# The lead of GpSimd's gathers over the products that use them, in a two-layer graph attention kernel

## The chip, the cores and the metric

One Trainium2 chip, one of its cores. The metric is the device time of one execution in microseconds. Every run below is of the same program with the same inputs on one core, so there is nothing between cores to wait for.

## The reference

A graph of 3125 nodes with 128 features and 50000 edges goes through two layers of attention with two heads. The edges are sorted by their target `dst`, and the targets are drawn so that low numbers are common (3125 times the square of a uniform number); the sources `src` are random. Cut to what matters, a layer is

```
q, k, v = x @ qw + qb, x @ kw + kb, x @ vw + vb          # each 3125 x 2 x 128
alpha = sum(q[dst] * k[src]) / sqrt(128)                 # one number per edge and head
w = softmax of alpha over the edges with the same dst
h = mean over heads of segment_sum(w * v[src], dst) + x @ sw + sb + x @ lin_w + lin_b
```

and the result is the layer norm of `x + layer2(layer1(x))`. All of it is in float32.

## The kernel before

**Tiling.** The 50000 edges are cut into 391 chunks (`CHUNKS`) of 128, one edge per partition. The nodes are cut into 25 bins (`BINS`) of 128. A *step* is a pair of a chunk and a bin in which the chunk has targets. As the edges are sorted, the steps form a staircase of 391 + 24 = 415, padded to 416 (`STEPS`): the step number of a chunk is the chunk's number plus the number of the bin. So chunk 390 is first used at step 414, and chunk 150 at step 153.

**What a step does.** The keys are not formed. `table` holds, for every node of a bin, the query already multiplied with the key weights, in three bfloat16 parts. For step t TensorE forms the *hot product* (`step_t`, line 772; its three matmuls are line 781): a one-hot matrix of the targets times the bin's table. It gives every edge its target's row, and it signals `t_ready`. VectorE multiplies this row with the gathered row of the edge's source and sums it (`step_alpha`, line 1070, instructions at line 1076), which gives the *alpha* of both heads and signals `alpha_ready`. Alphas are collected in ten blocks of 26 to 48 steps (`SIZES`). After a block its maxima are scanned, and then the chunks' *weighted products* follow one block behind: ScalarE makes the weights (`weigh`, line 591), TensorE multiplies them with the same gathered rows (`step_u`, line 793, signal `u_ready`) and VectorE adds the result to `acc` (`step_add`, line 1107). `slots()` writes out this order; every engine walks it.

**The gathers.** GpSimd (line 452) issues one indirect DMA per chunk. It fetches the 128 source rows of 512 bytes from `x` in layer 0 and from `h_rows`, the written result of layer 0, in layer 1. The rows go to slot c % 98 of the ring `gathered` (`RING` = 98). Ahead of a gather GpSimd waits for up to three things: that the weighted products have released the slot (line 447), that the alphas are no more than `LEAD` = 24 behind (line 449), and that the DMA eight gathers back has landed (line 451). SyncE waits for the gathers' landings in order (line 395) and counts them in `landed`. A hot product waits for that count (line 779), so product t starts only when the chunk of step t is there.

**Start and end of a layer.** In layer 0 GpSimd gathers as soon as `src_e`, the transposed sources, is ready. The other engines prepare first: weights, node tables, step tables. A good part of this preparation lies between the first steps (`late_prepare`, `masks` and `first_hots` on VectorE, lines 1017 to 1055), and until step 22 each step also makes one tile of `table` (`split`, lines 1003 to 1014 on VectorE). One instruction of VectorE makes the one-hots of eight steps (line 1067). After its last step each layer divides by the sums, multiplies with the value weights and adds the skip path. Layer 1 can only gather when all of `h_rows` is written (line 440).

Of the kernel before, what the change touches and what calls it, by code (L numbers as in the profile page):

```python
# [36 lines left out]
STARTS = tuple(int(n) for n in np.cumsum((0,) + SIZES))  # L37
NBLK, BLK, STEPS = len(SIZES), max(SIZES), STARTS[-1]
RING = 98
LEAD = 24  # L40
UN = 4
RB, LOAD_AHEAD = 8, 4
BC = 8
# [41 lines left out]
def program(nc, A, out):  # L85
# [8 lines left out]
    with ctx:  # L94
# [3 lines left out]
        def sem(name):  # L98
            return ctx.enter_context(nc.semaphore(name))
# [160 lines left out]
        S = {n: sem(n) for n in SEMS}  # L260
# [31 lines left out]
        def bins_of(etype, step):  # L292

            _, v = nc.values_load_multi_w_load_instructions(
                bin_i[0:1, step:step + RB], engines=[etype], min_val=0, max_val=BINS - 1,
                skip_runtime_bounds_check_because="a step's bin is step - chunk, within 0..24 by the staircase")
            return v

        def tiles_of(etype, step):

            _, v = nc.values_load_multi_w_load_instructions(
                tile_i[0:1, step:step + RB, :].rearrange("o s v -> o (s v)"), engines=[etype], min_val=0, max_val=CHUNKS,
                skip_runtime_bounds_check_because="a step's tile of nodes, within 0..24 by the staircase, and the number of "
                                                  "chunks up to its own, 1..CHUNKS")
            return [(v[2 * k].with_bounds(min_val=0, max_val=BINS - 1), (v[2 * k + 1] & 511).with_bounds(min_val=1, max_val=CHUNKS)) for k in range(RB)]

        def slots_of(etype, step):

            _, v = nc.values_load_multi_w_load_instructions(  # L309
                slot_i[0:1, step:step + RB], engines=[etype], min_val=0, max_val=RING - 1,  # L310
                skip_runtime_bounds_check_because="a chunk's slot is its number modulo RING")
            return v
# [103 lines left out]
        @block.gpsimd  # L416
        def _(pool):
            def iota(t, step, n, base_step):
                return nc.gpsimd.iota(t, [[step, n]], base=0, channel_multiplier=base_step,
                                      allow_small_or_imprecise_dtypes=True)  # L420
            nc.gpsimd.memset(src_i[:, CT - 1, :], 0).then_inc(S["src_pad"], 1)
            iota(col_f[:, :], 1, P, 0)
            iota(part_f[:, :], 0, 1, 1).then_inc(S["frame_set"], 1)
            nc.gpsimd.memset(dst_i[:, CT - 1, :], PAD_NODE).then_inc(S["pads_set"], 1)
            nc.gpsimd.memset(x_rows[:, BINS - 1, :], 0.0).then_inc(S["pads_set"], 1)

            nc.gpsimd.memset(bias_rows, 0.0).then_inc(S["pads_set"], 1)

            nc.gpsimd.memset(ends[:, :, :], 0.0)
            nc.gpsimd.memset(zeros[:, :], 0.0)  # L430
            iota(chunk_f[:, :], P, CT, 1)
            iota(chunk128[:, :], P * P, CT, P)
            iota(step_f, 1, STEPS, 0)
            iota(step128, P, STEPS, 0)
            iota(part128[:, :], 0, 1, P).then_inc(S["consts_set"], 1)
            nc.gpsimd.memset(gathered[:, :, F:C1], 1.0).then_inc(S["ones_set"], 1)
            for l, rows in enumerate((x_d, h_d)):
                if l == 1:
                    for k in range(2):
                        pool.wait_ge(h_saved[k], 16 * len(range(k, NGR, 2)))  # L440
                    nc.gpsimd.memset(gathered[:, :, F:C1], 1.0).then_inc(S["ones_set"], 1)  # L441
                for c in range(CHUNKS):
                    n = l * CHUNKS + c
                    if l == 0 and c in (0, P):
                        pool.wait_ge(S["prep_copied" if c else "src_e_ready"], 1)
                    if c >= RING:
                        pool.wait_ge(S["u_ready"], l * STEPS + c - RING + SPAN + 1)
                    if c > LEAD:
                        pool.wait_ge(S["alpha_ready"], l * STEPS + c - LEAD)
                    if n >= GQ:  # L450
                        pool.wait_ge(got[n % GQ], 16 * (n // GQ))
                    nc.gpsimd.indirect_dma_start(  # L452
                        out=gathered[:, c % RING, 0:F], out_offset=None, in_=rows[:, :],
                        in_offset=bass.IndirectOffsetOnAxis(ap=src_e[:, c:c + 1], axis=0),
                    ).then_inc(got[n % GQ], 16)
# [847 lines left out]
```

## Time and profile before

| | |
|---|---|
| median of 3 runs | 1171.17 us (1170.23 to 1176.98) |
| profiled execution | 1171.36 us, its span 1169.6 us |
| mean granted clock of TensorE | 0.949 of full speed |
| TensorE matmul busy | 955.7 us, 82% |
| VectorE busy | 970.1 us, 83% |
| ScalarE busy | 843.5 us, 72% |
| GpSimd busy | 754.8 us, 65% |
| mean DMA rate | 75 GB/s |

Busy time is the sum over the span, and no engine's share says by itself what the others wait for. Register, branch, semaphore and DMA-issuing instructions of the other engines are not counted as busy, but a gather of GpSimd is: it is an instruction of its own. "Idle before" is the time in which an engine stood ahead of an instruction, and the releaser is what ended it; "issue" means that nothing in the profile was waited for. Starts are microseconds from the start of the span. Layer 0 runs its steps from 29 us and its last weighted product ends at 562 us; layer 1 gathers from 592.8 us.

### The profile page before, as it was taken

What the parts mean: (1) busy time and instruction counts of PE and PEld (TensorE: products, weight loads), DVE (VectorE), ACT (ScalarE), POOL (GpSimd) and SP (SyncE); (2) the same over time, 40 slices, a digit from 0 to 9 for tenths busy, and PEclk for the clock granted to TensorE, in tenths of its full rate; (3) what the DMA queues carried; (4) which work ended last, traced back from release to release, by engine and by line L of the source; (5) the groups of instructions that cost most, each with busy time, mean ns of one, the idle gap of its engine ahead of it and who ended that gap; (6) DMA issues with size and microseconds to landing.
All of it is one profiled execution on the core that took longest, in us unless ns stands there. A gap on an engine that the chain in (4) does not pass through costs nothing. (4 is left out here: it accounts for less than half of the span.)

```text
span 1169.6 us, 33819 instructions
## 1 busy us (share of the span) xinstructions
PE 955.7 (82%) x6752; PEld 763.2 (65%) x6752; DVE 970.1 (83%) x5154; ACT 843.5 (72%) x2738; POOL 754.8 (65%) x801
## 2 busy tenths in 40 slices
PE   5778878788888888888876778878888888888886
PEld 4446667566666677777853556666666667676776
DVE  6898888788887878989778686879788878898986
ACT  4566768687878788887355565758787878898766
POOL 7567777777777777740057777777777777777100
PEclk9788999999999998999897898999999999999998
DMA  6222333333333333320033332332333333232001
GB/s 163 57 72 82 90 81 89 81 82 79 80 82 81 81 83 80 80 61 2 29 84 80 80 81 79 82 80 81 81 81 82 85 76 89 73 90 71 12 1 56
DMA packets 51522, 87.15 MB, mean 75 GB/s; under 512 B 16270, under 2 KB 24740, under 8 KB 51332
## 3 DMA queue, kind: packets, MB, share of 16 engines
q0 software_dynamic: 25024, 51.30, 17.7%
q10 hardware_dynamic: 17216, 27.80, 8.8%
q1 hardware_dynamic: 9091, 5.89, 1.7%
q8 instruction: 74, 1.21, 0.4%
q14 instruction: 117, 0.95, 0.3%
HBM read 81.58 MB, written 3.34 MB: 73 GB/s over the span
## 5 line engine op out<-in xcount | busy, mean ns | idle before, releaser
L591 ACT ACTIVATE whot<-apart,below 128x128 f32<-128x128 bf16 x1664 | 562.6, 389 | 116.7 <-PE ps L793 96.0
L793 PE MATMUL ps<-gathered,whot 128*128 x3328 | 553.7, 293 | 39.3 <-DVE acc L1107 14.7
L781 PE MATMUL ps<-table,hot_t 128*128 x2496 | 438.4, 285 | 116.3 <-SPq L396 57.7
L793 PEld LDWEIGHTS ps<-gathered,whot 128*128 128x128 f32 x3328 | 447.0, 196 | 109.2 <-issue 75.4
L1076 DVE SCALAR_TENSOR_TENSOR junk<-ps,gathered 128x129 f32<-128x129 f32 x1664 | 412.4, 285 | 112.1 <-PE ps L781 72.6
L452 POOL DMA_INDIRECT gathered<-in_x,src_e x391 | 376.6, 963 | 133.0 <-issue 56.4
L452 POOL DMA_INDIRECT gathered<-h_rows,src_e x391 | 374.4, 957 | 119.1 <-issue 60.0
L781 PEld LDWEIGHTS ps<-table,hot_t 128*128 128x128 bf16 x2496 | 249.4, 100 | 208.2 <-issue 167.0
L1107 DVE TENSOR_TENSOR acc<-ps,acc 128x258 f32 x832 | 351.3, 422 | 37.7 <-PE ps L793 21.2
L575 ACT ACTIVATE apart<-col_b,ndl_e 128x128 bf16<-128x128 bf16 x742 | 286.8, 387 | 0.4 <-issue 0.3
L1076 DVE DVE_READ_ACCUMULATOR junk<-ps,gathered 128x1 f32 x1664 | 135.3, 81 | 0.0
L1067 DVE TENSOR_SCALAR hot_t<-dl_bc,part_f 128x1024 bf16<-128x1024 bf16 x104 | 50.6, 487 | 0.9 <-issue 0.7
L441 POOL MEMSET gathered<- 128x98 f32 x1 | 0.3, 275 | 78.5 <-DMA h_rows<-table 78.5
L521 ACT COPY a_row<-ps 48x256 f32<-48x256 f32 (+5 forms) x20 | 7.3, 366 | 57.1 <-PE ps L803 53.2
L529 ACT COPY below<-ps 128x96 f32<-128x96 f32 (+5 forms) x20 | 4.5, 227 | 41.7 <-PE ps L824 41.7
L754 PE MATMUL ps<-qk,xT 128*128 128x258 f32 x100 | 33.9, 426 | 0.6 <-ACT xT L638 0.6
L512 ACT CAST table<-ps 128x258 bf16<-128x258 f32 x50 | 18.6, 372 | 19.4 <-PE ps L755 17.8
L1010 DVE TENSOR_TENSOR left<-ps,table 128x258 f32<-128x258 f32 x50 | 21.0, 420 | 10.8 <-ACT table L512 7.2
L893 PEld LDWEIGHTS ps<-wv,gathered 128*128 128x128 f32 x200 | 27.4, 212 | 0.7
L893 PE MATMUL ps<-wv,gathered 128*128 128x128 f32 x200 | 27.6, 295 | 0.0
L515 ACT CAST table<-left 128x258 bf16<-128x258 f32 x50 | 20.4, 408 | 4.0 <-DVE left L1010 3.4
L525 ACT ACTIVATE shrink<-drop 2x1 f32<-2x1 f32 x20 | 4.0, 202 | 25.3 <-DVE drop L1136 25.3
(188 smaller groups left out, 555.7 us busy)
## 6 DMA issues: line engine op xcount, KB each, us to landing
dl_bc<-local_dst_rows ACTq DMA_DIRECT2D x102, 256.0 KB
gathered<-in_x,src_e POOLq DMA_INDIRECT x391
gathered<-h_rows,src_e POOLq DMA_INDIRECT x391
h_rows<-table SPq DMA_DIRECT2D x6, 256.0 KB, 2.3
out<-x_rows SPq DMA_DIRECT2D x6, 256.0 KB
dl_bc<-local_dst_rows SPq DMA_DIRECT2D x2, 256.0 KB
table<-in_L_gnn_q_w ACTq DMA_DIRECT2D x2, 128.0 KB, 3.1
table<-in_L_gnn_k_w ACTq DMA_DIRECT2D x2, 128.0 KB, 4.5
```

The lines of the kernel that those rows point to most:

```text
L452: nc.gpsimd.indirect_dma_start(out=gathered[:, c % RING, 0:F], out_offset=None, in_=rows[:, :], in_offset=bass.IndirectOffsetOnAxis(ap=src ...
L515: nc.scalar.copy(table[:, k - 1, 1, :], left[:, (n - 1) % 2, :]).then_inc(S["part2"], 1)
L575: nc.scalar.activation(apart[:, c % UN, :], col_b[:, :], ACT.Square, bias=ndl_e[:, c:c + 1]).then_inc(S["apart_act"], 1)
L591: last = nc.scalar.activation(whot[:, c % UN, h, :], apart[:, c % UN, :], ACT.Exp, scale=FAR, bias=below[:, j % 2, h, o:o + 1])
L754: nc.tensor.matmul(bank_u[n % NB][:, 0:CW], xT[:, k * P:(k + 1) * P], qk[:, l, :], start=True, stop=False)
L781: last = nc.tensor.matmul(bank_t[n % NB][:, 0:CW], hot_t[:, n // BC % 2, t % BC, :], table[:, bass.ds(b, 1), part, :].rearrange("p o c -> ...
L793: last = nc.tensor.matmul(bank_u[n % NB][:, h * C1:(h + 1) * C1], whot[:, c % UN, h, :], gathered[:, bass.ds(slot, 1), :].rearrange("p o c ...
L893: last = nc.tensor.matmul(o, uT[q % 2][:, h, t * P:(t + 1) * P], wv[:, l, h * F:(h + 1) * F], start=False, stop=(t == k - 1 and h == HEADS ...
L1010: V.tensor_tensor(left[:, n % 2, :], bank_u[n % NB][:, 0:CW], table[:, k, 0, :], ALU.subtract).then_inc(S["left_ready"], 1)
L1067: V.tensor_scalar(hot_t[:, q % 2, :, :].rearrange("p k e -> p (k e)"), dl_bc[:, q % 2, :], part_f[:, 0:1], None, ALU.is_equal).then_inc(S[ ...
L1076: last = V.scalar_tensor_tensor(out=junk[:, t % 2, h, :], in0=bank_t[n % NB][:, h * C1:(h + 1) * C1], scalar=1.0, in1=gathered[:, bass.ds( ...
L1107: V.tensor_tensor(bin_acc, bank_u[n % NB][:, 0:CW], bin_acc, ALU.add).then_inc(S["u_added"], 1)
```

## The change

The wait on alphas ahead of a gather becomes a wait on hot products, and the constant lead of 24 becomes one that grows with the chunk's number: 6 at chunk 0, one more for each four gathers, and 24 from chunk 72 on. The rule has the same form in both layers, as the chunk's number starts anew in each. Gathers with c no larger than the lead have no such wait: 0 to 24 before, 0 to 8 after.

```
-LEAD = 24
+LEAD, LEAD_FIRST, LEAD_RISE = 24, 6, 4
...
-                    if c > LEAD:
-                        pool.wait_ge(S["alpha_ready"], l * STEPS + c - LEAD)
+                    lead = min(LEAD, LEAD_FIRST + c // LEAD_RISE)
+                    if c > lead:
+                        pool.wait_ge(S["t_ready"], l * STEPS + c - lead)
```

Nothing else differs: the same instructions do the same work on every engine, and both other waits of GpSimd stay.

## Rows read from the trace of the kernel before

**Rows 1.** Page, costliest groups: busy, mean ns of one, idle before, releaser.
```profile
...
L452 POOL DMA_INDIRECT gathered<-in_x,src_e x391 | 376.6, 963 | 133.0 <-issue 56.4
...
L1067 DVE TENSOR_SCALAR hot_t<-dl_bc,part_f 128x1024 bf16<-128x1024 bf16 x104 | 50.6, 487 | 0.9 <-issue 0.7
...
```

**Rows 2.** Line 452 until 18.5; timeline of GpSimd: start, duration, idle before, releaser.
```profile
...
L452 POOL DMA_INDIRECT gathered<-in_x,src_e x10: 941/946/1097, 6.2 to 17.7; - x10
...
10.20 0.94 POOL L452 DMA_INDIRECT gathered<-in_x,src_e  x1 [0.30 <-issue]
11.45 0.95 POOL L452 DMA_INDIRECT gathered<-in_x,src_e  x1 [0.30 <-issue]
...
27.79 1.16 POOL L452 DMA_INDIRECT gathered<-in_x,src_e  x1 [0.30 <-issue]
```

**Rows 3.** Line 452, 64 to 513; waits of GpSimd there: us, times, longest.
```profile
...
L452 POOL DMA_INDIRECT gathered<-in_x,src_e x356: 940/945/1305, 64.1 to 512.8; - x178
...
POOL gathered L452 <- DVE junk L1076: 26.2, 86, 0.3
...
```

**Rows 4.** Line 452 in layer 1, 592 to 1086.
```profile
...
L452 POOL DMA_INDIRECT gathered<-h_rows,src_e x391: 940/945/1222, 592.8 to 1085.1; - x196
...
```

**Rows 5.** Waits of TensorE in 64:130, 200:270 and 593:640, in this order.
```profile
...
PE ps L781 <- SPq L396: 1.6, 2, 1.0
...
PE ps L781 <- SPq L396: 6.4, 10, 1.3
...
PE ps L781 <- SPq L396: 10.5, 10, 2.0
...
```

**Rows 6.** Hot products (line 781): 28.8 to 63.5, timeline, and 64 to 205.
```profile
...
L781 PE MATMUL ps<-table,hot_t x36: 273/338/422, 28.9 to 63.0; 128*128 x36
...
60.89 0.83 PE L781 MATMUL ps<-table,hot_t 128*128 x3 [3.95 <-DVE table L1014]
...
62.59 0.85 PE L781 MATMUL ps<-table,hot_t 128*128 x3
...
64.31 0.55 PE L781 MATMUL ps<-table,hot_t 128*128 x3
...
64.00:205.00 141.00, 69.42 (x407) 40.86 (x407) 0.95 0.33 85
...
```

**Rows 7.** Waits of GpSimd in 0:64, and its timeline at gather 34.
```profile
...
POOL gathered L452 <- DVE junk L1076: 13.8, 6, 5.5
...
62.90 0.95 POOL L452 DMA_INDIRECT gathered<-in_x,src_e  x1 [0.57 <-DVE junk L1076]
...
```

**Rows 8.** Timeline of VectorE: a one-hot, and the end of an alpha.
```profile
...
28.04 0.48 DVE L1067 TENSOR_SCALAR hot_t<-dl_bc,part_f 128x1024 bf16<-128x1024 bf16 x1
...
62.55 0.07 DVE L1076 DVE_READ_ACCUMULATOR junk<-ps,gathered 128x1 f32 x1
...
```

**Rows 9.** Timeline near 210: gather 150, and products 152 and 153 in one row.
```profile
...
209.56 0.94 POOL L452 DMA_INDIRECT gathered<-in_x,src_e  x1 [0.30 <-PE ps L793]
...
211.86 0.89 PE L781 MATMUL ps<-table,hot_t 128*128 x6
...
```

**Rows 10.** End of layer 0: gather 390, its product, the last weighted products.
```profile
...
512.80 0.94 POOL L452 DMA_INDIRECT gathered<-in_x,src_e  x1 [0.30 <-issue]
...
521.71 0.50 PE L781 MATMUL ps<-table,hot_t 128*128 x3
...
558.78 3.19 PE L793 MATMUL ps<-gathered,whot 128*128 x20
```

**Rows 11.** End of layer 1: product of gather 390, the last weighted products.
```profile
...
1092.50 0.50 PE L781 MATMUL ps<-table,hot_t 128*128 x3
...
1130.74 2.06 PE L793 MATMUL ps<-gathered,whot 128*128 x13
```

**Rows 12.** Timeline of layer 1: gather 8 and the sixth product.
```profile
...
602.82 0.95 POOL L452 DMA_INDIRECT gathered<-h_rows,src_e  x1 [0.30 <-issue]
...
603.24 0.50 PE L781 MATMUL ps<-table,hot_t 128*128 x3
...
```

## The prediction, made before the changed kernel was run

> **What bounds the kernel now.** I read the costliest groups of the page first: GpSimd issues 391 gathers a layer, each 963 ns of its own time [rows 1]. That GpSimd stands at 65% busy hides what this means; the timeline of its start shows it. Ten gathers start between 6.2 and 17.7, one every 1.25 us where nothing disturbs them (10.20, 11.45): 0.94 us of work and 0.30 us of "issue", in which it waits for nothing [rows 2]. No wait for an alpha stands ahead of these, so 1.25 us is what a gather costs when nothing holds it back. Next comes the same line from 64 us to the end of layer 0: 356 gathers, 64.1 to 512.8, so 355 intervals of 1.264 us; the longest wait on an alpha is 0.3 us, the same as before every gather [rows 3]. GpSimd never stands there. Layer 1 has 390 intervals from 592.8 to 1085.1, 1.262 us each [rows 4]. TensorE's waits show the other side. Its hot products (line 781) wait for SyncE's count of landed gathers for 1.6 us in 64 to 130, 6.4 us in 200 to 270, and 10.5 us in 593 to 640 [rows 5]. In layer 1 the products run close behind the gathers from the outset; in layer 0 they have caught up by 200 us. From there the gather stream sets the pace, with the other engines not far under it.
>
> In layer 0 the gathers have a head start. They begin at 6.2, the first product at 28.9, and up to product 11 the products crawl: 36 matmuls are 12 products, the last at 62.59, held by preparation on VectorE (once for 3.95 us) [rows 6]. GpSimd uses this to run up to 24 alphas ahead. Only there does the present rule hold it, for 13.8 us in six waits, the last before gather 34 at 62.90 [rows 7].
>
> **The change, part by part.**
>
> The smaller lead at the start. Gather c waits for c - lead products, with lead = 6 + c // 4 up to 24. Gathers 0 to 8 have no such wait. Gather 9 (lead 8) needs product 0, which ends near 29.4; before, it started at 17.7 [rows 2, 6]. Gathers 9 to 23 then follow the crawling products. Gather 23 has lead 11 and needs product 11: 62.59 + 0.85 = 63.44 [rows 6]. From release to start I take what the gather at 62.90 shows behind an alpha that ends at 62.62, 0.28 us [rows 7, 8]. So gather 23 starts at 63.7. From there each gather is allowed before GpSimd is free: gather 25 (lead 12) needs product 12, done at 64.9, while GpSimd comes to it at 66.2 [rows 6]. Gather 35 starts 12 intervals later, at 63.7 + 12 x 1.25 = 78.7, or 78.9 at 1.264 us, where it was 64.1 [rows 3]. **The gather stream is 14.5 us later**, from there on. Product 11 itself is not moved: its gather, number 11, goes out near 34.
>
> Does the stream recover? Only if GpSimd stood idle later, and it does not up to 512.80 [rows 3]. Gather 390 starts at 512.80 + 14.5 = 527.3. What hides the delay for a while is the distance of the products. From 64 to 205 one comes every 1.04 us (407 matmuls, three each, in 141 us) [rows 6]. Counted from product 12 at 64.31, that puts the product of chunk 35 near 90, 26 us behind its gather before and 11 us after. The gap closes by 0.21 us a chunk down to 2.7 us [rows 9]: at about chunk 145 before, and at about chunk 75, some 130 us in, after. Late next is then the hot product, and behind it alphas and weighted products.
>
> The end of layer 0. Behind gather 390 lies a tail that no gather bounds. In layer 0 the last weighted product ends at 561.97, 49.2 us behind the gather; in layer 1, bound by gathers throughout, at 1132.80, 47.7 us behind it [rows 10, 11]. The new layer 0 resembles layer 1, so between 0 and 1.5 us is absorbed: 527.3 + 47.7 = 575.0, or 527.3 + 49.2 = 576.5, against 561.97. That is +13.0 to +14.5; I take +13.7, the middle.
>
> Products instead of alphas in the wait. A product ends before its alpha, so a gather is freed about a step earlier, but that pays only where the wait binds, and from gather 24 on it does not: 0. The wait instructions, 16 more in a layer (c from 9 to 24), cost nothing, as the interval is 1.25 us without waits and 1.264 us with up to three [rows 2, 3]. If GpSimd's 0.30 us did not cover them, the difference of 0.014 us for each of 32 is 0.4 us; nothing excludes as much the other way.
>
> Layer 1. Gather 8 goes out at 602.82 with five products done (the sixth starts at 603.24) [rows 12]: 3 ahead, against a permitted 8. The lead never binds: 0.
>
> The preparation itself. Gathers 9 to 34, 26 of them, ran beside it, and 15 will. Could VectorE be quicker without them? Its one-hot at 28.04 started inside the gather of 27.79, and it was the gather that grew, to 1.16 us [rows 2, 8]; over the whole kernel, with gathers going all the time, 104 of these one-hots had 0.9 us of idle time ahead of them in all [rows 1]. I take 0. The bounds: -10.3 us, if each of 11 gathers gone had held VectorE up for its 0.94 us; above, nothing, as no work is added there. The Trainium skill (SBUF — State Buffer, section Who interferes with whom) says that a VectorE instruction in a two-port mode and GpSimd lock each other out for the whole instruction, and that the one issued later waits. By that rule alone the sum could fall to +3.4 us. The rows here show GpSimd paying, off the path in this stretch.
>
> Sum: +13.7 on the profiled execution's 1171.36 us (span 1169.6) gives **1185 us**. The median of the runs, 1171.17, is 0.2 us away.
>
> **Rivals.**
>
> The end of the layer absorbs more. The hot product of gather 390 stands 8.9 us behind it (521.71 against 512.80) [rows 10], while the closest one follows in 2.7 us (209.56 to 212.2) [rows 9]. If the difference, 6.2 us, is all slack, the sum is +8.3 us: 1179.6. Against it: in layer 1 this distance is still 7.4 us [rows 4, 11], though gathers bound it from the start, so most of it is the pace of the other engines and moves along. Chance 0.16.
>
> The preparation runs quicker without gathers beside it (place: 17.7 to 63.4 us, price up to 10.3 us): 1175 to 1181. Against it stand the one-hots above. Chance 0.05.
>
> Not slower: GpSimd makes up for the delay, because 1.264 us is no floor but is set by waits that are late by a little. From 64 to 513 it would need 1.264 - 14.5 / 355 = 1.223 us; at that the result is 1171, and below 1.19 us it is under 1159. Against it: the undisturbed intervals at the start are 1.25 us [rows 2]. The same result has the case that the change is idle, gathers 9 to 23 not being on the way to the end. Chance 0.08, of which 0.03 faster by over 1%.
>
> The lead binds a second time, at gathers 24 to 60, where the margin is 1.3 us at gather 25, or in layer 1 when products are late: each us that GpSimd stands is one at the end, up to some +4: 1189. Only the narrow margin speaks for it. Chance 0.11.
>
> The forecast, +11.7 to +15.5 us: 0.60.
>
> **Numbers.** For this kernel 1% (11.7 us) is about what a measurement can tell from no change. Slower by over 1%: the forecast and the second binding, 0.71, and 0.02 of the absorbing case: 0.73. Within 1%: 0.14 + 0.05 + 0.05 = 0.24. Faster: 0.03. The range leaves out the not-slower case, the preparation case and the far end of the absorbing one: 1177 to 1190.
>
> **What would show it.** Gather 9 of layer 0 starts between 29.5 and 30, gather 23 between 63.5 and 64, and GpSimd's waits before 64 name line 781 and come to some 30 us, where they named line 1076. Gather 35 starts near 78.8, gather 390 near 527, with no wait above 0.3 us between. TensorE's waits for landed gathers begin near 130 us. Layer 1 is unchanged in length and starts 13.7 us later. The prediction is wrong if the intervals of the gathers fall under 1.25 us, if product 11 ends elsewhere than at 63.4, or if layer 0 ends less than 12 us later although gather 390 starts at 527.

## The result, and the profile after

The changed kernel takes 1185.48 us (median of ten runs, 1182.12 to 1188.88) against 1170.92 us for the kernel before (median of ten, 1168.33 to 1176.98). The ratio is 1.012, with a 95% interval of 1.0102 to 1.0138: 14.6 us slower, where 13.7 us were forecast. Its profiled execution has a span of 1183.9 us, 14.3 us more than before.

First the head of the page after: the busy times of the engines, to be read against the table of before.

```profile
span 1183.9 us, 33851 instructions
## 1 busy us (share of the span) xinstructions
PE 965.2 (82%) x6752; PEld 767.4 (65%) x6752; DVE 972.6 (82%) x5154; ACT 844.6 (71%) x2738; POOL 756.7 (64%) x801
```

Nothing is busier by more than 10 us, and GpSimd by 2 us. The 32 instructions more are the 16 waits of each layer. The loss is standing time, and it begins in the timeline of GpSimd in layer 0 (columns: start, duration, what, and in brackets the idle time before with its releaser). The lines are gathers 8, 9, 22, 23, 24 and 35.

```profile
16.46 0.94 POOL L453 DMA_INDIRECT gathered<-in_x,src_e  x1 [0.30 <-issue]
31.72 0.94 POOL L453 DMA_INDIRECT gathered<-in_x,src_e  x1 [14.32 <-PE ps L782]
...
63.16 0.98 POOL L453 DMA_INDIRECT gathered<-in_x,src_e  x1 [4.35 <-PE ps L782]
64.88 0.94 POOL L453 DMA_INDIRECT gathered<-in_x,src_e  x1 [0.74 <-PE ps L782]
66.12 0.94 POOL L453 DMA_INDIRECT gathered<-in_x,src_e  x1 [0.30 <-issue]
...
79.86 0.94 POOL L453 DMA_INDIRECT gathered<-in_x,src_e  x1 [0.30 <-issue]
```

Gather 9 waits for 14 us, and gather 23, released by product 11 (63.75 + 0.85 = 64.60), is the last that waits for more than 0.30 us. Twelve intervals on, gather 35 starts at 79.86, where it was 64.1 [rows 3]. The waits of GpSimd, until 64 us and then from 79 to 529 (us in total, times, longest):

```profile
POOL gathered L453 <- PE ps L782: 29.1, 9, 14.3
POOL gathered L453 <- issue: 4.0, 13, 0.3
...
```

```profile
POOL gathered L453 <- issue: 44.8, 147, 0.3
POOL gathered L453 <- PE ps L794: 26.2, 86, 0.3
POOL gathered L453 <- PE ps L782: 24.7, 81, 0.3
POOL gathered L453 <- DMA gathered<-in_x,src_e: 13.1, 43, 0.3
```

The wait on line 782, 29.1 us, takes the place of the 13.8 us on line 1076 [rows 7], and after that there is nothing above the 0.30 us that stands ahead of every gather, as in [rows 3]. The delay therefore reaches the end of the layer. Gather 390 of layer 0 and the last weighted products, then the first gather of layer 1 and its last weighted products:

```profile
528.55 0.95 POOL L453 DMA_INDIRECT gathered<-in_x,src_e  x1 [0.30 <-issue]
...
572.77 3.34 PE L794 MATMUL ps<-gathered,whot 128*128 x21
...
606.62 0.95 POOL L453 DMA_INDIRECT gathered<-h_rows,src_e  x1 [0.24 <-issue]
...
1143.73 3.46 PE L794 MATMUL ps<-gathered,whot 128*128 x22
```

Gather 390 is 15.7 us later than in [rows 10], the end of layer 0 (576.11) 14.1 us, the first gather of layer 1 13.8 us [rows 4]. Layer 1 from there to its last product takes 540.6 us, and took 540.0 [rows 4, 11].

### The profile page after: what moved, and what is told of

The parts are those of the page before. It is cut to its first block and busy times, and to the rows that moved or that the text cites. A ratio compares the mean times of both kernels' runs of the same rounds, so it can differ in the third digit from the quotient of the medians.

```text
span 1183.9 us, 33851 instructions
## 1 busy us (share of the span) xinstructions
PE 965.2 (82%) x6752; PEld 767.4 (65%) x6752; DVE 972.6 (82%) x5154; ACT 844.6 (71%) x2738; POOL 756.7 (64%) x801
## 5 line engine op out<-in xcount | busy, mean ns | idle before, releaser
L794 PE MATMUL ps<-gathered,whot 128*128 x3328 | 553.7, 293 | 39.2 <-DVE acc L1108 14.6
L782 PE MATMUL ps<-table,hot_t 128*128 x2496 | 442.9, 286 | 122.2 <-SPq L396 60.2
L755 PE MATMUL ps<-qk,xT 128*128 128x258 f32 x100 | 36.6, 454 | 0.6 <-ACT xT L639 0.6
L1088 DVE TENSOR_SCALAR apart<-ncol_b,ndl_e 128x128 bf16<-128x128 bf16 x90 | 22.0, 244 | 0.0
```

Source lines behind the costliest of these rows:

```text
L755: nc.tensor.matmul(bank_u[n % NB][:, 0:CW], xT[:, k * P:(k + 1) * P], qk[:, l, :], start=True, stop=False)
L782: last = nc.tensor.matmul(bank_t[n % NB][:, 0:CW], hot_t[:, n // BC % 2, t % BC, :], table[:, bass.ds(b, 1), part, :].rearrange("p o c -> ...
L794: last = nc.tensor.matmul(bank_u[n % NB][:, h * C1:(h + 1) * C1], whot[:, c % UN, h, :], gathered[:, bass.ds(slot, 1), :].rearrange("p o c ...
L1088: V.tensor_scalar(apart[:, c % UN, :], ncol_b[:, :], ndl_e[:, c:c + 1], None, ALU.not_equal).then_inc(S["apart_dve"], 1)
```

## The experiments

Two explanations were on the table. The one of the prediction: the gathers of layer 0 are a stream that never stands after 64 us, so what counts is how late the stream is once the waits are over, and nothing else. Its rival: a small lead costs by itself, over the first 72 chunks, by the extra waits, or by counting in products. Every experiment is an edit of the kernel before, timed in interleaved runs against it. A loss or gain in us is the difference of the medians: the kernel before took 1170.64 us beside the first four experiments and 1171.57 us beside the other four. Starts are those of the one profiled execution of each kernel.

### One wait alone

```
                         (line 449 stays)
+                    if l == 0 and c == 23:
+                        pool.wait_ge(S["t_ready"], 12)
```

> The kernel before, with one wait more in the whole program: gather 23 of layer 0 also waits for hot product 11. Theory (the gather stream: GpSimd never stands after 64 us, so whatever delays it at gather 23 is passed on to the end of layer 0): gather 23 starts near 63.7, gather 35 near 78.8 instead of 64.1, and the time is that of the changed kernel, +13 to +14.5 us on the kernel before, ratio 1.011 to 1.013. Rival (the loss comes from the small lead as such: few gathers in flight through the whole first hundred chunks, 16 more waits in each layer, or products instead of alphas): one wait costs next to nothing, ratio under 1.004.

Measured: 1182.82 us, ratio 1.0105 (1.008 to 1.013), so 12.2 us slower, just under the 13 to 14.5 us expected. One wait in a program of 782 gathers makes most of the loss, and the interval holds the changed kernel's 1.012. Gathers 22, 23 and 35 in its timeline:

```profile
34.19 1.09 POOL L454 DMA_INDIRECT gathered<-in_x,src_e  x1 [0.30 <-issue]
64.06 0.94 POOL L454 DMA_INDIRECT gathered<-in_x,src_e  x1 [28.78 <-PE ps L783]
...
79.52 0.94 POOL L454 DMA_INDIRECT gathered<-in_x,src_e  x1 [0.30 <-DMA gathered<-in_x,src_e]
```

28.78 us of standing and 15.4 us of delay at gather 35. At gather 390 the delay is 13.7 us (526.49), and the end of layer 0 is 13.1 us later (575.10). The rival had expected a ratio under 1.004, and as the explanation of the loss it falls. The 2.4 us that the changed kernel loses beyond this one are not told from none by the intervals, so a small share of the small lead itself is not excluded.

The companion puts the same kind of wait where the changed kernel has its longest:

```
                         (line 449 stays)
+                    if l == 0 and c == 9:
+                        pool.wait_ge(S["t_ready"], 1)
```

> The kernel before, with one wait more: gather 9 of layer 0 also waits for hot product 0, which is the first and longest wait of the changed kernel (14 us there). Theory (the gather stream): gathers 9 to 28 are some 12 us later, but the kernel before holds gathers 29 to 34 for alphas anyway, until 62.9 us, so the delay is gone by gather 33 to 34 and the time is that of the kernel before: ratio 0.998 to 1.002. Rival (any us that GpSimd stands at the start is a us at the end, or gathers missing beside the preparation matter for themselves): +10 to +12 us, ratio 1.009 or more, or below 0.998 if the preparation gets quicker without them.

Measured: 1170.52 us, ratio 0.9996 (0.9981 to 1.0012). The timeline at gathers 8, 9, 34 and 35:

```profile
16.44 0.94 POOL L454 DMA_INDIRECT gathered<-in_x,src_e  x1 [0.30 <-issue]
30.07 0.94 POOL L454 DMA_INDIRECT gathered<-in_x,src_e  x1 [12.69 <-PE ps L783]
...
63.58 0.94 POOL L454 DMA_INDIRECT gathered<-in_x,src_e  x1 [0.30 <-issue]
64.83 0.94 POOL L454 DMA_INDIRECT gathered<-in_x,src_e  x1 [0.30 <-issue]
```

GpSimd stands 12.69 us and nothing is lost, since the kernel before stood 13.8 us a little later for its alphas [rows 7], and here it no longer does: gather 35 is at 64.83 against 64.1. The pair shows that neither the length nor the number of the waits tells what they cost. What tells it is how late the last gather that is held starts.

### The two halves of the change

```
-                    if c > LEAD:
-                        pool.wait_ge(S["alpha_ready"], l * STEPS + c - LEAD)
+                    lead = min(LEAD, 6 + c // 4)
+                    if c > lead:
+                        pool.wait_ge(S["alpha_ready"], l * STEPS + c - lead)
```

> The changed kernel's rising lead, 6 to 24, but counted in alphas as before. Theory: gather 23 then waits for alpha 11, which ends at 64.9 instead of product 11 at 63.4, and gathers 24 and 25 for alphas 11 and 12 (66.6); the chain ends with gather 28 to 35 following alphas 14 on: gather 35 near 81.4, 2.6 us later than with products. So +15.5 to +17.2 us on the kernel before, ratio 1.013 to 1.015. Rival (products are what costs, for instance because GpSimd reacts to TensorE's signals late): this kernel is quicker than the changed one, ratio under 1.010.

Measured: 1187.05 us, ratio 1.0131 (1.0103 to 1.0158): 16.4 us slower than before by the medians. Gather 35 starts at 82.34, 2.5 us later than with products. Its median is 1.6 us above the changed kernel's, which the intervals don't separate; the sign and the traces agree with the theory. Against the rival that counting in products is what costs, the ratio had to come out under 1.010, and it is clear of that.

```
-                        pool.wait_ge(S["alpha_ready"], l * STEPS + c - LEAD)
+                        pool.wait_ge(S["t_ready"], l * STEPS + c - LEAD)
```

> The other half of the change alone: the lead stays 24, counted in hot products instead of alphas. Theory: the waits before gathers 30 to 34 get shorter, since product 7 ends 6.9 us before its alpha and product 9 6.2 us before; gather 35 waits for product 10 (61.7) and starts at 62.0 instead of 64.1, gather 36 for product 11 (63.7 instead of 65.6). The stream is 1.8 us earlier from there on: -1.2 to -1.8 us, ratio 0.9985 to 0.999, hardly to be told from 1. Rival (products cost): ratio above 1.003.

Measured: 1170.26 us, ratio 0.9992 (0.9976 to 1.0007). The waits for products until 64 us come to 10.5 us, where those for alphas were 13.8. Gather 35 starts at 61.50, 2.6 us earlier than before, but it is not the last to be held. Gathers 35, 36 and 37:

```profile
61.50 0.98 POOL L452 DMA_INDIRECT gathered<-in_x,src_e  x1 [4.11 <-PE ps L781]
63.22 0.95 POOL L452 DMA_INDIRECT gathered<-in_x,src_e  x1 [0.74 <-PE ps L781]
64.94 1.10 POOL L452 DMA_INDIRECT gathered<-in_x,src_e  x1 [0.77 <-PE ps L781]
```

Gather 37 was at 66.88, so the stream is 1.9 us earlier from there, as expected (1.8). A gain of 0.4 us by the medians, 0.9 us by the ratio, is less than the interval can tell from none. Its upper end leaves counting in products at most 0.8 us of cost, so the rising lead is what does the harm.

### A smaller dose, and layer 1 alone

```
-                    if c > LEAD:
-                        pool.wait_ge(S["alpha_ready"], l * STEPS + c - LEAD)
+                    lead = min(LEAD, 12 + c // 4)
+                    if c > lead:
+                        pool.wait_ge(S["t_ready"], l * STEPS + c - lead)
```

> The changed kernel with a lead that starts at 12 instead of 6 (12 + c // 4, up to 24), counted in products. Theory (gather stream), with the products' times of the kernel before: gathers 29 to 33 wait for products 9 to 11 or thereabouts instead of 23, gather 35 starts near 68.7 (64.1 before, 79.9 changed): +4.3 us at the stream, less up to 1.5 at the end of layer 0, so +2.8 to +4.5 us, ratio 1.0025 to 1.004. Rival (what costs is a lead under 24 in the first 72 chunks, in proportion to how much is missing): half to two thirds of the changed kernel's loss, +7 to +9 us, ratio 1.006 to 1.008.

Measured: 1175.47 us, ratio 1.003 (1.0014 to 1.0045), so 3.9 us slower. This is the sharpest test of the two explanations by a number. Summed over the chunks, this kernel's leads are short of 24 by 312 where the changed kernel's are short by 684, nearly half. The loss is about a quarter, where the rival had expected +7 to +9 us. Gather 35 is only 5.1 us late (69.21), and the last to wait is gather 31:

```profile
62.48 0.95 POOL L453 DMA_INDIRECT gathered<-in_x,src_e  x1 [4.18 <-PE ps L782]
64.20 0.95 POOL L453 DMA_INDIRECT gathered<-in_x,src_e  x1 [0.77 <-PE ps L782]
65.46 0.94 POOL L453 DMA_INDIRECT gathered<-in_x,src_e  x1 [0.30 <-issue]
```

The same product 11 releases gather 31 here at 64.20 and gather 23 at 64.88 in the changed kernel: eight gathers further on, so 10 us less of delay.

```
-                    if c > LEAD:
-                        pool.wait_ge(S["alpha_ready"], l * STEPS + c - LEAD)
+                    lead = min(LEAD, 6 + c // 4) if l else LEAD
+                    if c > lead:
+                        pool.wait_ge(S["t_ready" if l else "alpha_ready"], l * STEPS + c - lead)
```

> The change in layer 1 alone; layer 0 keeps 24 alphas. Theory: in layer 1 gathers go out 3 to 4 ahead of the products where 8 and more are permitted, so nothing waits: ratio 0.9985 to 1.0015, and GpSimd has no wait above 0.3 us after 592 us. Rival (the waits for products cost at 16 gathers more, or bind when products are late): layer 1 longer by 1 to 4 us, ratio 1.001 to 1.004.

Measured: 1171.64 us, ratio 0.9997 (0.9979 to 1.0014). In layer 1 GpSimd's longest wait for a product is 0.3 us. The change does nothing there that the interval (-2.5 to +1.6 us) can tell from none.

### Work on GpSimd instead of a wait

```
...
+                    if l == 0 and c >= 36 and c % 4 == 0:
+                        if c > 36:
+                            pool.wait_ge(S["idle_done"], (c - 36) // 4)
+                        nc.gpsimd.memset(idle_tile[:, :], 0.0).then_inc(S["idle_done"], 1)
```

The tile `idle_tile` (128x98) and the semaphore `idle_done` are new too.

> The kernel before with more work on GpSimd in layer 0 alone: from chunk 36 on, one memset of a 128x98 tile that nobody reads ahead of every fourth gather, 89 in all. The lead and its waits are untouched. A memset of this shape took 0.28 us in the kernel before. Theory (GpSimd never stands after 64 us, so its work adds up to the end of layer 0): 89 x 0.27 = 24 us if nothing else is added, less up to 1.5 us at the end: +22 to +40 us (more if each memset and its semaphore cost an issue gap of their own), and the growth of the time equals the growth of the interval of the gathers times their number, within 2 us. Rival (GpSimd at 65% busy has room, the gaps of 0.30 us take the memset in): under +5 us.

Measured: 1176.36 us, ratio 1.0038 (1.0023 to 1.0054), so 4.8 us slower. Expected were +22 to +40 us, more than four times as much; the rival, that the gap of 0.30 us takes the memset in, had said under +5 us, and on the size it was right. The timeline around gathers 39 to 41:

```profile
69.27 0.94 POOL L457 DMA_INDIRECT gathered<-in_x,src_e  x1 [0.30 <-issue]
70.21 0.20 POOL L454 MEMSET idle_tile<- 128x98 f32 x1
70.57 0.95 POOL L457 DMA_INDIRECT gathered<-in_x,src_e  x1 [0.16 <-issue]
71.83 0.95 POOL L457 DMA_INDIRECT gathered<-in_x,src_e  x1 [0.30 <-issue]
```

The memset takes 0.20 us and lies almost whole in the gap ahead of the gather: 69.27 to 70.57 is 1.30 us, 0.05 more than an interval without it. Over the layer (from gather 41 to 390) the stream is 5.7 us longer than in the kernel before, and gather 390 is 5.5 us later, at 518.31. So the growth of the time follows the growth of the stream within 1 us, as expected: 5.5 us of the one, 4.8 us of the other, with no lead or wait of the kernel before touched. What was wrong is that work of GpSimd adds to the stream in full: most of these 0.20 us fit in the gap.

### The other way

```
-                    if c > LEAD:
-                        pool.wait_ge(S["alpha_ready"], l * STEPS + c - LEAD)
+                    if c > 48:
+                        pool.wait_ge(S["alpha_ready"], l * STEPS + c - 48)
```

> The other way: the kernel before with LEAD = 48 alphas instead of 24. Theory: GpSimd never stands in the preparation, gather 35 starts near 50.5 instead of 64.1, 13.6 us earlier, and the wait for the ring's slots just does not bind (its margin at chunk 98 is about 2 us after the shift). If the stream alone set the pace of layer 0, the time would fall by 13.6 us; the other engines are not far behind it (the product of gather 390 stands 8.9 us behind its gather, against 2.7 us at least), so I expect the products to run at their own pace for longer and a gain of 5 to 12 us: ratio 0.990 to 0.996. Rival (the other engines set layer 0's pace from 205 us on as much as the gathers do): no gain, ratio above 0.998; the products of the later chunks then stand far behind their gathers.

Measured: 1160.57 us, ratio 0.9907 (0.9874 to 0.994), so 11 us faster than the kernel before and 25 us faster than the changed one: it beats both. No wait of GpSimd for alphas is longer than 0.3 us, from its first gather on. Gather 35 and gather 390 of layer 0, and the last weighted products:

```profile
52.65 1.10 POOL L452 DMA_INDIRECT gathered<-in_x,src_e  x1 [0.30 <-issue]
...
502.24 0.94 POOL L452 DMA_INDIRECT gathered<-in_x,src_e  x1 [0.30 <-issue]
...
545.83 3.78 PE L793 MATMUL ps<-gathered,whot 128*128 x24
```

Gather 35 is 11.5 us and gather 390 10.6 us earlier than in [rows 3, 10], and the layer ends at 549.61, 12.4 us earlier. The profiled execution is the fastest of the four (1158.50 us). The other engines kept up with the earlier stream, which had been the doubt. It now leaves GpSimd nothing to gain by a lead: it issues without standing from 6.2 us to the end of the layer.

## Why the prediction was right or wrong, point by point

The bound. That the gather stream sets the pace of layer 0 is shown by moving it both ways, by waits and, in the kernel with the memsets, by work. The tail is the time from the start of gather 390 to the end of the last weighted product of layer 0.

| kernel | gather 35, us later | gather 390, us later | tail, us | time, us more |
|---|---|---|---|---|
| 48 alphas | -11.5 | -10.6 | 47.4 | -11.0 |
| one wait at gather 9 | +0.7 | -1.1 | 49.7 | -0.1 |
| 24 products | -2.6 | -0.9 | 48.9 | -0.4 |
| before | 0 | 0 | 49.2 | 0 |
| change in layer 1 alone | -0.9 | +0.2 | 47.6 | +0.1 |
| first lead 12 | +5.1 | +4.4 | 48.9 | +3.9 |
| memsets | -0.2 | +5.5 | 47.8 | +4.8 |
| one wait at gather 23 | +15.4 | +13.7 | 48.6 | +12.2 |
| the change | +15.7 | +15.7 | 47.6 | +14.6 |
| rising lead in alphas | +18.2 | +18.1 | 47.6 | +16.4 |

The time follows gather 390 within 2 us in every row.

The smaller lead. Right in mechanism and in place: gather 23 and product 11 are the pair that counts, and the release took 64.88 - 64.60 = 0.28 us, as taken. The size was 1.2 us off, as the preparation ended later: product 0 starts at 30.93 instead of 28.87 and product 11 ends at 64.60 instead of 63.44.

```profile
30.93 1.15 PE L782 MATMUL ps<-table,hot_t 128*128 x6 [1.09 <-DVE hot_t L1068]
...
63.75 0.85 PE L782 MATMUL ps<-table,hot_t 128*128 x3
```

Three of the prediction's own signs missed by this: gather 9 came at 31.72 and not between 29.5 and 30, gather 23 at 64.88 and not between 63.5 and 64, and product 11 ended elsewhere than at 63.4, which the prediction had named as a sign of being wrong. About half of the 2 us at product 0 is there before the first instruction that the change touches, gather 9, which stood at 17.7: TensorE's first transpose of a weight matrix is released by a DMA that lands 1.0 us later, as its row after and its row before show.

```profile
13.47 0.45 PE L707 MATMUL ps<-ident,table 128*128 128x128 f32 x1 [5.29 <-DMA bk<-in_L_gnn_k_b]
```

```profile
12.46 0.45 PE L706 MATMUL ps<-ident,table 128*128 128x128 f32 x1 [4.28 <-DMA bk<-in_L_gnn_k_b]
```

Where the other half comes from is open. Over the ten profiled kernels product 11 ends between 62.2 (one wait at gather 9) and 65.0 us (48 alphas). The kernel with the change in layer 1 alone runs the program of the kernel before up to there, and ends it at 62.5 instead of 63.4. So a difference of 1 us comes without any change.

The preparation itself. In the kernel with one wait at gather 23 GpSimd starts 4 gathers between the start of product 0 and the end of product 11, where it started 17 before, and the stretch takes 34.3 us for 34.6 before. In the three kernels that start no gather from 17.7 us to product 0, it starts at 29.1 (one wait at gather 9), 30.4 (rising lead in alphas) and 30.9 (the change), not earlier than the 28.9 of before. A price anywhere near 10.3 us is excluded by this. The forecast's 0 is not contradicted, and the scatter allows no closer word.

No recovery. Right: no wait above 0.3 us from 79 to 529, and gather 390 at 528.55 for the 527.3 of the sum. The interval did not fall: 1.264 us in the mean, as before. In the nine kernels without memsets the 355 intervals take 446.9 to 450.4 us together, which is how closely a delay is passed on; the kernel with one wait at gather 23 took back 1.7 of its 15.4 us there.

Where the cover is used up. Here a term was mis-sized, without weight for the total. The products were to meet the gathers at about chunk 75, some 130 us in. They first follow a gather within 3 us at chunk 58, some 110 us in, so the sign that TensorE's waits for gathers begin near 130 us missed too. The working took the mean of 1.04 us a product from 64 to 205 us, while at gather 60 the product stands 3.4 us behind where at gather 35 it stood 10.1: the gap closes by 0.27 us a chunk there, not 0.21. The working's start was right by a slip: product 35, counted from product 12 at 1.04 us each, would come at 64.31 + 23 x 1.04 = 88.2, not near 90, but the traces before and after have it at 90.1 and 90.0.

The end of layer 0. The tail behind gather 390 took 47.6 us, layer 1's value (47.7) and not layer 0's own of before (49.2), which looks like the absorption of 0 to 1.5 us that the prediction argued for. The table does not bear that reason out. The kernel with the change in layer 1 alone has the program of before in layer 0 and also has 47.6 us; and over a stream that moves from 10.6 us earlier to 18.1 us later the tail stays within 47.4 to 49.7 us and does not follow it. So it differs by some 2 us from one execution to another, and the 49.2 us of the one trace that was read is on the high side. The rival with 6.2 us of slack was wrong: the product of gather 390 still stands 7.3 us behind it.

```profile
535.85 0.50 PE L782 MATMUL ps<-table,hot_t 128*128 x3
```

The stream was 1.2 us later than the 14.5 forecast, and the tail took back 0.8 us more than the 0.8 that the middle value allowed, so the end of layer 0 came out at +14.1 for +13.7. The median of the runs is +14.6. That the sum is good to 1 us is in part luck: two terms, each known to 1 or 2 us, missed in opposite ways.

Products for alphas: 0 was taken, and the experiment shows 0.9992 with one in its interval. Layer 1: 0, shown by the kernel with the change in layer 1 alone.

The rivals. A second binding of the lead did not occur, though the margin at gather 25 was about 1 us (product 12 ends at 66.32, GpSimd comes to the gather at 67.4). That GpSimd makes up the delay is excluded by the intervals.

## What to carry to other kernels

An engine at 65% busy can be the one that sets the pace, if every one of its instructions comes with a fixed gap; compare the interval with the one it has when nothing holds it, and not its share. A limit on such an engine costs what the *last* binding wait leaves as a delay: a wait of 12.7 us ahead of a later wait cost nothing, and a single wait at the wrong gather cost 12 us. So a stream that paces a stage should never stand in the stage's slow start, even if its products are not needed for long; the head start it builds there is the only one it gets.

## What the runs showed of the hardware

The 0.30 us that stands ahead of each gather is not dead for GpSimd: a memset of 0.20 us fits in it at a cost of 0.05 us in the timeline, or 0.06 us as the mean over the layer. And a gather that starts inside a long VectorE pass over two operands in SBUF grows, while the passes don't. From the kernel with 48 alphas, which gathers all through the preparation:

```profile
50.05 1.47 DVE L1019 TENSOR_TENSOR table<-table 48x1270 bf16<-48x1270 f32 x1
50.37 1.97 POOL L452 DMA_INDIRECT gathered<-in_x,src_e  x1 [0.30 <-issue]
51.44 1.48 DVE L1020 TENSOR_TENSOR in_last<-table 48x1280 bf16<-48x1280 f32 x1
```

The gather takes 1.97 us instead of 0.94 and spans most of one pass and the first 0.9 us of the next; the passes take 1.47 and 1.48 us, and line 1021's like pass took 1.48 us in the kernel before while GpSimd stood (50.84 to 56.29):

```profile
51.34 1.48 DVE L1021 TENSOR_TENSOR in_first<-table 48x1280 bf16<-48x1280 f32 x1
```

How much a gather grows depends on where in the pass it starts, as it ends 0.90 us after the next pass has started. That holds for this one (50.37 + 1.97 = 52.34, next pass at 51.44) and for the one behind it, which starts late in a pass, at 52.65, takes only 1.10 us and ends at 53.75, with the next pass at 52.85. In the kernel before it holds for the gather at 48.90, which takes 1.94 us. The Trainium skill (SBUF — State Buffer, section Who interferes with whom) says that a VectorE instruction with two inputs in SBUF contends with a GpSimd instruction that reads SBUF. A gather reads its indices there, and this trace agrees as far as GpSimd's side goes, with 1.0 us. This growth of 1.0 us and smaller ones ahead of it are why that kernel's gather 35 came at 52.65 and not at the expected 50.5.
